# A network of attention stages on eight cores: parts of four small stages move from VectorE to GpSimd, three copies to ScalarE, the top-k shift takes three operations, and twelve heads' scores are ordered behind a query product

### What does this kernel compute?

```python
def _topk_cross_attn(h, ctx, ...):
    q = (h @ w_q + b_q).reshape(B, L, H, D)                  # H = 16, D = 8
    k, v = ...                                               # of (ctx @ w_kv + b_kv), Lc = 1601
    scores = jnp.einsum('bqhd,bkhd->bhqk', q, k) / jnp.sqrt(jnp.float32(D))
    top_s, top_i = jax.lax.top_k(scores, TOPK)               # TOPK = 16
    attn = jax.nn.softmax(top_s, axis=-1)
    ...
    return o @ w_co + b_co

# layer 1: qkv1, q1, mlp1
h = _self_attn(_ln(x) * (1 + sc_msa) + sh_msa, ...);        x = x + h * g_msa
h = _topk_cross_attn(_ln(x) * (1 + sc_mca) + sh_mca, ...);  x = x + h * g_mca
h = _swiglu(_ln(x) * (1 + sc_mlp) + sh_mlp, ...);           x = x + h * g_mlp
# layer 2: qkv2, q2, mlp2
x = x + g_sa * (attend(qkv of _ln(x) modulated) @ sa_proj_w + sa_proj_b)
x = x + (attend(_ln(x) @ q_w + q_b, context) @ ca_proj_w + ca_proj_b)
x = x + g_ff * (gelu(_ln(x) modulated @ fc1_w + fc1_b) @ fc2_w + fc2_b)
# layer 3: q3
return x + (attend(ada_ln(x) @ Wq + bq, context) @ Wp + bp)
```

### What was edited?

In the four stages of `LATE_STAGES` (batch 1's q1 and batch 0's mlp1, qkv2 and q2) the addition to x ahead of the statistics, the normalised rows and the middle part of the product's split run on GpSimd instead of VectorE; the gate's products in front of the addition stay on VectorE (`xgate`, `mlpgate`). In the three attentions of `LATE_TURNS` the copy of the turned output runs on ScalarE. The top-k shift is found negated in three VectorE operations instead of four, and GpSimd turns its sign. The first second-pass scores of the steps 1 to 3 of batch 1's first self attention follow batch 0's q1 product in the plan. The lengths changed in `plan` enter the simulated order.

```diff
+HELD_BACK = 1
+LATE_STAGES = ((1, 1), (0, 2), (0, 3), (0, 4))
+LATE_TURNS = (("s", 1), ("x", 0), ("s", 2))
...
     def small(b, t, after):
         name, rank = STAGES[t], LATER if b == 0 and 2 <= t < 5 else -1000 + 10 * t + b
         one = "early" if b == 0 and t < 2 else "one"
+        late = (b, t) in LATE_STAGES
+        if late:
+            add("POOL", ("lateadd", b, t), 1.3, after, rank)
+            after = [(("lateadd", b, t), 0.15)]
         add("DVE", ("stats", b, t), 0.85, after, rank)
         add("POOL", ("root", b, t), 1.1, [(("stats", b, t), 0.15)], rank)
-        add("DVE", ("rows", b, t), 0.65, [(("root", b, t), 0.15)], rank)
-        add("PE", ("turnx", b, t), 0.7, [(("rows", b, t), 0.15)], rank, (one, ("turnx", b, t)))
+        rows_made = ("laterows" if late else "rows", b, t)
+        add("POOL" if late else "DVE", rows_made, 1.0 if late else 0.65, [(("root", b, t), 0.15)], rank)
+        add("PE", ("turnx", b, t), 0.7, [(rows_made, 0.15)], rank, (one, ("turnx", b, t)))
...
+            if (b, t + 1) in LATE_STAGES:
+                add("DVE", ("mlpgate", b, t), 0.6, [(("down", b, t), 0.2)], rank, None, [("down", b, t)])
+                return [(("mlpgate", b, t), 0.15)]
...
-        add("DVE", ("rem", b, t), 1.5 if both else 0.75, [(("vals", b, t), 0.15)], rank)
-        add("POOL", ("lo", b, t), 1.4 if both else 0.7, [(("rem", b, t), 0.15)], rank)
+        if late:
+            add("POOL", ("laterem", b, t), 2.2 if both else 1.1, [(("vals", b, t), 0.15)], rank)
+        else:
+            add("DVE", ("rem", b, t), 1.5 if both else 0.75, [(("vals", b, t), 0.15)], rank)
+        add("POOL", ("lo", b, t), 1.4 if both else 0.7, [(("laterem" if late else "rem", b, t), 0.15)], rank)
...
-                add("DVE", ("known", l, n), 1.0 if kind == "topk" else 0.3, known + free, soon - 0.5)
+                add("DVE", ("known", l, n), 0.8 if kind == "topk" else 0.3, known + free, soon - 0.5)
...
                 if u == 0 and n > 0:
                     after = after + [(("st", l, n - 1, len(lane.units(n - 1)) - 1), 0)]
+                if u == 0 and (l, a) == ("s", 1) and g >= HELD_BACK:
+                    after = after + [(("projqk", 0, 1), 0.1)]
...
-        add("DVE", ("turnC", l, a), 0.45, [(("turn", l, a), 0.2)] + ([(("proj", l, a - 1), 0.1)] if a > 0 else []), -1500, None,
-            [("turn", l, a)])
+        add("ACT" if (l, a) in LATE_TURNS else "DVE", ("turnC", l, a), 0.45,
+            [(("turn", l, a), 0.2)] + ([(("proj", l, a - 1), 0.1)] if a > 0 else []), -1500, None, [("turn", l, a)])
         add("PE", ("proj", l, a), 1.5, [(("turnC", l, a), 0.15)], -1500, (one, ("proj", l, a)))
+        after_it = STAGES.index({"s": ("qkv1", "qkv2"), "x": ("q1", "q2", "q3")}[l][layer]) + 1
+        if (b, after_it) in LATE_STAGES:
+            add("DVE", ("xgate", l, a), 0.55, [(("proj", l, a), 0.2)], -1500, None, [("proj", l, a)])
+            return [(("xgate", l, a), 0.15)]
         add("DVE", ("addx", l, a), 1.0, [(("proj", l, a), 0.2)], -1500, None, [("proj", l, a)])
...
+        least_shift = sb("least_shift", [128, 2, HQ * QT])
...
                     whole, rows_left = stat[l][:, n % 2, :], left[l]
+                    if lanes[l].steps[n][3] == "topk":
+                        pool.tensor_scalar(whole, least_shift[:, n % 2, :], -1.0, None, ALU.mult).then_inc(negated, 1)
+                        pool.wait_ge(negated, n + 1)
...
+                def late_add(b, t):
+                    if STAGES[t] == "qkv2":
+                        pool.wait_ge(mlp_gated[b], QT)
+                    elif STAGES[t] == "mlp1":
+                        pool.wait_ge(gated_ready["x"], QT * (b + 1))
+                    else:
+                        pool.wait_ge(gated_ready["s"], QT * (SELF_OF[STAGES[t - 1]] * B + b + 1))
+                    x = X[:, b * QT:(b + 1) * QT, :]
+                    pool.tensor_tensor(x, x, gated[b], ALU.add).then_inc(late_added, 1)
+
+                def late_rows(b, t):
+                    pool.wait_ge(root_ready, nth("root", b, t))
+                    for i in range(QT):
+                        last = pool.tensor_scalar(normed[b][:, i, :], X[:, b * QT + i, :], mean_var[b][:, i, 0:1],
+                                                  inverse[b][:, i:i + 1], ALU.subtract, ALU.mult)
+                    last.then_inc(late_rows_ready, 1)
+
+                def late_remain(b, t):
...
+                    for k in range(n):
+                        pool.tensor_tensor(remains[b][k], value[b][k], parts[b][k][:, 0, :], ALU.subtract).then_inc(late_part, 1)
+                    for k in range(n):
+                        pool.wait_ge(late_part, begun + k + 1)
+                        last = pool.tensor_copy(parts[b][k][:, 1, :], remains[b][k])
+                    last.then_inc(late_mids_ready, 1)
...
+                def copy_out(l, a):
+                    act.wait_ge(out_turned[l], nth("turn", l, a))
+                    if a > 0:
+                        act.wait_ge(y_ready[l], nth("proj", l, a - 1))
+                    act.activation(o_norm_t[l][:, :], bank("turn", l, a)[:, 0:T], ACT.Copy).then_inc(out_copied[l], 1)
...
                         dve.scalar_tensor_tensor(stat[l][:, 3, :], least, -1.0, biggest, ALU.mult, ALU.max).then_inc(link, 1)
-                        dve.tensor_scalar(stat[l][:, 2, :], biggest, -1.0, EXP_SPAN, ALU.mult, ALU.add).then_inc(link, 1)
-                        dve.wait_ge(link, 3 * n + 1)
-                        dve.scalar_tensor_tensor(stat[l][:, 4, :], stat[l][:, 3, :], TIE_MARGIN, least, ALU.mult, ALU.subtract
+                        dve.wait_ge(link, 2 * n + 1)
+                        dve.scalar_tensor_tensor(stat[l][:, 4, :], stat[l][:, 3, :], -TIE_MARGIN, least, ALU.mult, ALU.add
                                                  ).then_inc(link, 1)
-                        dve.wait_ge(link, 3 * n + 3)
-                        dve.tensor_tensor(stat[l][:, n % 2, :], stat[l][:, 2, :], stat[l][:, 4, :], ALU.min).then_inc(shift_known, 1)
+                        if n >= 2:
+                            dve.wait_ge(negated, n - 1)
+                        dve.wait_ge(link, 2 * n + 2)
+                        dve.scalar_tensor_tensor(least_shift[:, n % 2, :], biggest, EXP_SPAN, stat[l][:, 4, :], ALU.subtract, ALU.max
+                                                 ).then_inc(shift_known, 1)
```

More of the change, by code:

```diff
@@ L770, in net @@
         s_ready, s_free, seconds_ready, first_ready = per_lane("s_ready"), per_lane("s_free"), sem("seconds_ready"), sem("first_ready")
-        link, shift_known = sem("link"), sem("shift_known")
+        link, shift_known, negated = sem("link"), sem("shift_known"), sem("negated")
         pool_step, parts_ready, shift_turned, shift_copied = (
@@ L779, in net @@
         x_added = per_lane("x_added")
+        late_added, late_rows_ready, late_part, late_mids_ready = (
+            sem(name) for name in ("late_added", "late_rows_ready", "late_part", "late_mids_ready"))
         v_loaded, v_rest_loaded = per_lane("v_loaded"), sem("v_rest_loaded")
@@ L784, in net @@
             sem(name) for name in ("qk_made", "vals_ready", "remain_part", "mids_ready", "split_ready", "v_projected", "v_ready"))
-        up_made, silu_ready, gelu_ready, swiglu_ready, down_made, mlp_gated, mlp_added = (
-            sem(name) for name in ("up_made", "silu_ready", "gelu_ready", "swiglu_ready", "down_made", "mlp_gated", "mlp_added"))
+        up_made, silu_ready, gelu_ready, swiglu_ready, down_made, mlp_added = (
+            sem(name) for name in ("up_made", "silu_ready", "gelu_ready", "swiglu_ready", "down_made", "mlp_added"))
+        mlp_gated = [sem(f"mlp_gated{b}") for b in range(B)]
         stored, v_stored = ([sem(f"{what}{b}") for b in range(B)] for what in ("stored", "v_stored"))
@@ L804, in wait_for @@
             kind, at = work[0], work[1]
+            if kind == "turnC":
+                eng.wait_ge(out_copied[at], work[2] + 1)
+                return
+            if kind == "xgate":
+                eng.wait_ge(gated_ready[at], QT * (work[2] + 1))
+                return
+            if kind == "mlpgate":
+                eng.wait_ge(mlp_gated[at], QT)
+                return
             signal = {"red": s_free, "shiftC": shift_copied, "exp": p_ready, "ocopy": o_copied, "norm": norm_ready,
-                      "turnC": out_copied, "addx": x_added, "pv": pv_done}.get(kind)
+                      "addx": x_added, "pv": pv_done}.get(kind)
             signal = signal[at] if signal else {"xt": xt_ready, "vals": vals_ready, "vadd": v_ready, "silu": silu_ready,
@@ L975, in root @@
                     pool.tensor_tensor(inverse[b][:, :], spread[b][:, :], power[:, :], ALU.pow).then_inc(root_ready, 1)
+                def late_add(b, t):
[14 more added lines that the diff above has]
+                def late_remain(b, t):
+                    n = SPLITS[STAGES[t]]
+                    pool.wait_ge(vals_ready, nth("vals", b, t))
```

(44 more changed lines are left out.)

### Where does the old version spend its time?

The page is one execution under the profiler, slowest core; times in us unless marked ns, Lnnn a source line. Parts: engine busy times, 40 slices in busy tenths (PEclk is TensorE's granted clock), DMA queues, the critical chain, the costliest instruction groups (busy, mean ns, idle before and its releaser), DMA issues.

```text
span 1025.3 us, 27065 instructions; the slowest of 8 cores (1007.3 to 1025.3 us)
## 1 busy us (share of the span) xinstructions
PE 821.6 (80%) x11064; PEld 481.2 (47%) x11064; DVE 762.6 (74%) x1217; ACT 659.8 (64%) x1260; POOL 156.3 (15%) x408
## 2 busy tenths in 40 slices
PE   6449886645777777887687789996899999999997
PEld 5228764423333333333342333564555666566664
DVE  6735133489998999999899997667577788688870
ACT  4132134312777778887564689984776888788896
POOL 3120332213332324100001000001000000000000
PEclk9569795755898999999888999998999999999999
DMA  8678115243224343320103112224032234223200
GB/s 214 104 173 222 44 28 136 66 73 74 75 68 113 84 100 85 69 68 12 37 8 87 38 36 62 64 56 112 11 89 63 68 81 88 58 55 80 51 4 7
DMA packets 73984, 75.91 MB, mean 74 GB/s; under 512 B 10233, under 2 KB 66103, under 8 KB 71736
## 3 DMA queue, kind: packets, MB, share of 16 engines
q1 hardware_dynamic: 73430, 74.09, 31.1%
q10 hardware_dynamic: 432, 0.10, 0.0%
HBM read 50.20 MB, written 23.86 MB: 72 GB/s over the span
## 4 chain that ended last, share of the span: by engine, by line
PE 45%; DVE 19%; ACT 11%; issue 6%; DMA 4%; SPq 1%; POOL 0%; ACTq 0%; DVEq 0%
PE net_psum L1100 13%; PE net_psum L1053 11%; PE net_psum L1073 9%; ACT net_probs L1279 8%; DVE net_space L1388 6%; DVE net_top_a L1384 5%; DVE net_top_b L1404 4%; PE net_psum L1081 2%; DVE net_partial L1398 2%; ACT net_space L1266 2%; DMA net_side_space<-ctx_turned 1%; PE net_psum L1175 1%; PE net_psum L1160 1%; DVE net_stat_s L1398 1%; PE net_psum L1184 1%
## 5 line engine op out<-in xcount | busy, mean ns | idle before, releaser
L1279 ACT ACTIVATE net_probs<-net_psum,net_exp_bias_plain 128x512 f32<-128x512 f32 (+1 forms) x464 | 284.3, 688 | 63.5 <-PE net_psum L1073 61.1
L1398 DVE TENSOR_REDUCE net_partial<-net_psum 128x1 f32<-128x512 f32 (+1 forms) x416 | 252.6, 662 | 58.9 <-PE net_psum L1053 58.3
L1053 PE MATMUL net_psum<-ks_cross,qs_cross 128*32 128x512 bf16 (+3 forms) x2304 | 220.7, 340 | 47.9 <-DVE net_space L1388 38.5
L1073 PE MATMUL net_psum<-qs_cross,ks_cross 128*32 128x256 bf16 (+1 forms) x3680 | 228.8, 274 | 24.6 <-ACT net_probs L1279 15.7
L1100 PE MATMUL net_psum<-net_probs,net_values_x 128*32 128x256 f32 (+1 forms) x2496 | 171.2, 389 | 13.6 <-ACT net_probs L1279 11.4
L1073 PEld LDWEIGHTS net_psum<-qs_cross,ks_cross 128*32 128x32 bf16 (+1 forms) x3680 | 126.8, 97 | 103.1 <-ACT net_probs L1279 39.3
L1279 ACT ACTIVATE net_probs<-net_psum,net_exp_bias_topk 128x512 f32<-128x512 f32 (+1 forms) x208 | 135.3, 688 | 35.4 <-PE net_psum L1081 34.8
L1266 ACT ACTIVATE net_space<-net_psum 128x512 bf16<-128x512 f32 (+1 forms) x208 | 116.8, 597 | 26.5 <-PE net_psum L1073 26.3
L1053 PEld LDWEIGHTS net_psum<-ks_cross,qs_cross 128*32 128x32 bf16 (+1 forms) x2304 | 76.4, 97 | 114.1 <-DVE net_space L1388 42.2
L1384 DVE MAX8 net_top_a<-net_psum 128x8 f32<-128x1601 f32 x64 | 116.6, 1821 | 16.8 <-PE net_psum L1053 16.5
L1404 DVE MAX8 net_top_b<-net_space 128x8 f32<-128x1601 f32 x64 | 116.9, 1826 | 1.7
(11 more groups left out here) (260 smaller groups left out, 893.9 us busy)
## 6 DMA issues: line engine op xcount, KB each, us to landing
ks_cross<-k_cross SPq DMA_DIRECT2D x72, 300.2 KB
k_cross<-net_side_space SPq DMA_DIRECT2D x30, 192.0 KB
net_values_x<-v_cross SPq DMA_DIRECT2D x12, 432.0 KB, 4.2
v_cross<-net_side_rows SPq DMA_DIRECT2D x30, 144.0 KB
qs_cross<-q_parts SPq DMA_DIRECT2D x24, 150.0 KB, 6.8
q_parts<-w_mod_sb SPq DMA_DIRECT2D x15, 192.0 KB, 2.6
q_parts<-w_first_sb SPq DMA_DIRECT2D x15, 192.0 KB, 2.4
ks_self<-k_self SPq DMA_DIRECT2D x48, 48.0 KB
```

The source lines that it names most:

```text
L1053: last = pe.matmul(out[s0:s1, at:at + c1 - c0], qs[l][g][0:ROWS_ALL, h, qt * 128 + s0:qt * 128 + s1], ks[l][g][0:ROWS_ALL, h, c0:c1], star ...
L1073: last = pe.matmul(bank("st", l, n, u)[s0:s1, i * width:(i + 1) * width], ks[l][g][0:ROWS_ALL, h, c * 128 + s0:c * 128 + s1], qs[l][g][0:R ...
L1279: act.activation(probs[0:p, slot["probs", l, n, c][0], q0:q0 + BANK], bank("st", l, n, u)[0:p, :], ACT.Exp, bias=exp_bias["topk" if kind = ...
L1398: dve.tensor_reduce(out, psum[:, first_bank, 0:k * width].rearrange("p (k n) -> p k n", k=k), AX.X, ALU.max, negate=True).then_inc(s_free[ ...
```

### How long did it take before?

| | before |
|---|---|
| median of 3 runs | 1022.96 us (1019.41 to 1026.23) |
| the profiled execution's own time | 1027.07 us |
| its span on the slowest core (of 1007.3 to 1025.3 us) | 1025.3 us |
| TensorE matmul busy | 821.6 us (80%) |
| VectorE busy | 762.6 us (74%), 1217 instructions |
| ScalarE busy | 659.8 us (64%) |
| GpSimd busy | 156.3 us (15%), 408 instructions |
| mean granted TensorE clock of the slowest core | 0.901 |

### What was predicted before the run?

The prediction took VectorE to bound the kernel from 206 to 609 us and TensorE behind that. Savings of 8.5 and about 2.5 us summed to 11 us, about 1012; expecting less, it forecast 1014 us, range 1004 to 1024.

### Faster or slower?

New time over old: 1.0111, so slower.

The changed kernel is slower: a median of 1034.64 us beside 1022.65 us for the kernel before, 6 runs each, ratio 1.0111 with a 95% interval of 1.0083 to 1.0140. The spans of its cores in the profiled execution were 1019.9 to 1031.1 us.

What follows compares the result with a forecast made beforehand.

Steps and rivals of the forecast that it cites:

- VectorE sets the pace up to the last top-k tile: From 206 to 609 us VectorE's 64 top-k tiles bound the kernel; work leaving it before 609 us should move the end.
- 11 us were forecast: Sum of 8.5 us of work leaving VectorE after 206 us and about 2.5 us from an earlier top-k start.
- 9.3 were summed: VectorE work removed: additions 1.7, row normalisations 2.4, query splits 2.7, copies 1.2, top-k step operations 1.3 us; 8.5 us count.
- The start of the top-k comes 2.5 us sooner: At 186 to 206 us, holding back twelve heads' scores lets batch 0's transposes and query product start about 2.5 us sooner.
- GpSimd's slower work makes batch 0's query late: Before batch 0's second cross scores, GpSimd lengthens the chain by 2 to 4 us; an earlier top-k end can meet it.
- Behind the top-k the time is fixed: After 609 us TensorE is busy 370.2 of 398 us; work leaving VectorE there should not move the end.
- the new plan as a risk: New order delays batch 0's query chain; TensorE starves after the top-k: 1028 us; slower by over 1% had chance 0.05.

### Why was the prediction wrong?

The main cause of the slower time is the order of one DMA queue. Planned anew, SyncE's queue issued three key loads of 300.2 KB ahead of the query loads for the first steps (of four heads each) of batch 1's second cross attention. It then issued another three, with a query load and two value loads, ahead of the shift of the first of these steps, the 6 KB that TensorE needs for its second pass over the keys. On core 1 TensorE stood 6.4 us for the query and 4.2 us for the shift. With three entries of that queue moved to the front and nothing else altered, the changed kernel went from 1.0111 of the kernel before to 0.9954 of it (0.9928 to 0.9980), from 1031.9 to 1015.9 us. The same disorder put into the kernel before made it 1.0198 of itself (1.0166 to 1.0229).

- **VectorE sets the pace up to the last top-k tile, and work taken from it there shortens that phase: right in this kernel, but not by itself.** The phase went from 399.3 to 394.9 us and, with its earlier start, the top-k ended 8.0 us sooner (mean of eight cores); 11 us were forecast. VectorE's busy time fell from 762.8 to 755.6 us over the run, 7.2 us where 9.3 were summed; the sum counted each piece in full, while busy time counts pieces that overlap once. With the change's operations in the old order of work the phase did not shrink at all (400.0 us); VectorE's waits for score tiles of TensorE grew from 7.8 to 12.5 us on core 1. With the new order but the old operations it took 405.8 us. A saved microsecond of the busiest engine counts only where the orders of the others let it.
- **The start of the top-k comes 2.5 us sooner by holding back twelve heads' scores: about right, at some 2 us.** It came 3.6 us sooner in the two profiles, but profiles with one order there differ by up to 2.6 us among themselves. The three kernels that kept the old order there started the top-k at 198.9 to 201.5 us, the five with the new order at 196.6 to 199.1, 2.2 us sooner in the mean. From the end of batch 0's normalised rows to its query product, core 1 took 3.2, 3.9 and 4.4 us in the old order, and 1.2, 1.9 and 1.9 us in three kernels of the new one. The holding back was not tried alone.
- **GpSimd's slower work makes batch 0's query late, so that an earlier end of the top-k can meet it: the meeting came, at 3.6 us, but GpSimd's pace was not the reason.** The first maximum of the next attention followed the last top-k tile by 0.6 us before and by 4.2 us after. In the changed kernel's core 1 the query load is issued at 597.93 us, after the last top-k tile at 597.30; before, it was issued at 591.81, 8.9 us ahead of that tile's end. GpSimd is slower at the work: the normalised rows took 1.59 us for the two tiles in place of 0.59, and the addition 0.73 in place of 0.43. The Trainium skill, "GPSIMD Engine Reference", section "Performance versus the Vector engine", has an addition of two operands take 1.96 times as long on GpSimd; the trace has 1.7 times on the addition, and 2.4 times (799 against 339 ns) on the normalised rows, another operation. Yet with these operations in the old order the query load went out at 584.90 us and the gap was 0.7 us, and with the old operations in the new order it went out at 607.25 us and the gap was 5.7 us. The new order put that chain of work late. With the three small transfers moved to the front, 3.4 us were still lost here.
- **Behind the top-k the time is fixed, so that what is gained before moves the end: this is the step that failed.** It was read from TensorE being busy 370 of 398 us there. The two first steps of batch 1's second cross attention went from 25.1 and 21.5 us to 33.6 and 28.5, 15.5 us, more than the whole gain. The prediction had named the new plan as a risk, but it put it on batch 0's query and on the held-back attention of batch 1, at 1028 us and with a chance of 0.05. The starvation came, and for a query, but mainly for batch 1's, 140 us later, and through loads that the diff does not mention.
- **Two rivals fell.** That GpSimd's slower operations cause the loss: with all of them in the old order the kernel took 1.0004 of the kernel before (0.9975 to 1.0032). That the second wait, for the shift, follows from the first, for the query: with only the query loads moved to the front the ratio was 1.0034 and the second wait stayed, with only the shift moved it was 1.0044 and the first stayed.

With the queue mended the kernel was 4.7 us faster than the one before, less than the 9 us of the forecast: the 3.4 us in front of batch 0's query were still lost, and batch 1's first step still took 27.0 us where it had taken 25.0.

Why a load of 150 KB takes so long behind the keys can be estimated. In the changed kernel the query loads are issued at 740.65 us, just after 900 KB of keys at 738.70, and the DMA engines moved 129 GB/s from 740 to 750 us. At that rate 900 KB are 7.0 us; from query load to first score it took 8.0 us. This stretch and the ones behind each of the two waits, on core 1 of the changed kernel:

```profile
740.00:750.00 10.00, 3.63 (x74) 2.00 (x69) 1.12 (x4) 4.00 (x8) 0.00 (x0) 0.71 0.63 129
...
748.00:754.00 6.00, 5.35 (x64) 2.92 (x68) 3.26 (x5) 1.10 (x2) 0.00 (x0) 0.50 0.03 6
...
776.00:784.00 8.00, 7.27 (x82) 4.13 (x86) 4.10 (x11) 3.00 (x5) 0.89 (x2) 0.50 0.01 3
```

TensorE is busy 3.63 of 10 us in the first (first number after the length). Behind each wait its granted clock (third from the end) is 0.50, the lower of its two levels, 1.2 GHz. The Trainium skill, "DMA: Bandwidth & Descriptors", section "Queues, rings and completion order", states that each DMA engine consumes the descriptors of a queue in ring order; the traces and both swaps of the queue agree with that.

What stays open: why the old order turned VectorE's saving into waits was read from the waits alone, and no run tells which wait of TensorE was behind it. Nor did a run move batch 0's query chain alone.

### What carries over to other kernels?

Where a plan from estimated lengths fixes the order of every engine, a small edit changes all orders; compare the order of each engine and of each DMA queue before and after, and look at the transfers that an engine waits for next: a small, urgent one should not be issued behind large loads that are needed two steps later. A planner that gives a load a short issue time and a fixed latency, whatever is queued ahead of it, cannot see this: the plan here gives a query load 0.06 us to issue and 2.2 us to land, and its own length fell from 889.5 to 885.4 us with the change that made the kernel slower. To tell operations from order, run the new operations in the old order and the old ones in the new order: here these were 1.0004 and 1.0266, and they put the loss on the order.

### What did the runs show of the hardware?

- A query load waited behind 900 KB of keys on the same queue: 8.0 us from its issue to the first score, against 2.7 us in the kernel before with the keys behind it, and 2.7 us again when only the queue's order was mended (core 1).
- A load that waits for its buffers holds up the issue of what stands behind it in the queue. With the keys put ahead of the shift in the kernel before, the shift's rows were ready at 770.05 us and it was issued at 775.25, behind key loads that waited for their buffers until 771.36.
- A wait costs more than its length. On core 1 the two waits were 6.4 and 4.2 us, 10.6 together, while the two steps in which they fell grew on that core by 18.0 us (from 23.7 and 21.5 to 34.8 and 28.4). Behind each wait TensorE ran at the lower of its two levels, 1.2 GHz: the mean granted clock was 0.50 from 748 to 754 us and from 776 to 784 us, where the kernel before had 1.00 from 735 to 780 us, and a value product of 16 matmuls at 749.46 us took 1.95 us beside 1.07 at 2.4 GHz. TensorE was busy 5.35 and 7.27 us in these two stretches; if that work takes half as long at the upper level, some 6 of the remaining 7.4 us are the clock's. This is an estimate; no run measured it apart.
